# Triangular inverse of a gated delta rule: splitting the copy of a product between VectorE and ScalarE, and replacing a masked subtraction by a predicated copy

### What is the reference?

```python
M = jnp.where(strict, bc[..., :, None] * jnp.exp(diff) * jnp.einsum('nbhtd,nbhsd->nbhts', kc, kc), 0.0)
Tinv = jax.scipy.linalg.solve_triangular(I + M, jnp.broadcast_to(I, M.shape), lower=True)
u0 = jnp.einsum('nbhts,nbhsd->nbhtd', Tinv, bc[..., None] * vc)
```

### What does the change do?

At each level 1 to 5, T1 is copied out with the sign turned and without the mask: the first bank of each c by VectorE, the second by ScalarE. X is then written by a predicated copy of the second product where the level's mask is not zero. ScalarE's order changes: at level l it does the two half copies first, then at most one other item (gate scaling at levels 1 and 2, a first tap at 3 and 5, SiLU at 4), then the projection's copy, then the copies into Y. TensorE waits for both engines' halves (Y of the level before stands ahead of ScalarE's half). The first ScalarE items of a level used to stand behind its Y copies.

```diff
-    A = [("v", g) for g in range(4)] + [("y", l, c) for l in range(TOP) for c in range(C)]
-    A.insert(A.index(("y", 4, 0)), "zs")
+    A = [("v", g) for g in range(4)] + [("y", 0, c) for c in range(C)]
+    for l in range(1, TOP):
+        A += [("t1", l, c) for c in range(C)] + ["zs"] * (l == 2) + [("y", l, c) for c in range(C)]
...
         if n in ("t1", "x") and job[1] < TOP:
-            return vm, job[:3]
+            return (am if n == "t1" and job[3] else vm), job[:3]
...
+        def level_bank(job):
+            return m.bank[:, bank_of(job), 0:PR * N64].rearrange("p (m n) -> p m n", m=PR)
...
                         for c in range(C):
                             pe.wait_ge(vm.sem, vm.after(e, ("t1", l, c)))
-                            pe.wait_ge(am.sem, am.after(e, ("y", l - 1, c)))
+                            pe.wait_ge(am.sem, am.after(e, ("t1", l, c)))
                             x_products(l, c)
...
                     for l in range(TOP):
+                        if l:
+                            for c in range(C):
+                                act.wait_ge(pm.sem, pm.after(e, ("t1", l, c, 1)))
+                                nc.scalar.activation(T1[:, c, 1], level_bank(("t1", l, c, 1)), ACT.Copy,
+                                                     scale=-1.0).then_inc(am.sem, 1)
+                        if l == 1:
+                            scaled_gates(range(NT // 2))
+                        if l == 2:
+                            scaled_gates(range(NT // 2, NT)).then_inc(am.sem, 1)
+                        if more and l in (3, 5):
+                            first_tap(e + 1, 1 - s, {3: 2, 5: 3}[l])
+                        if more and l == 4:
+                            silu(e + 1, 1 - s, 0)
...
-                        if l == 2:
-                            if more:
-                                first_tap(e + 1, 1 - s, 2)
-                            scaled_gates(range(NT // 2))
-                        if l == 3:
-                            scaled_gates(range(NT // 2, NT)).then_inc(am.sem, 1)
-                            if more:
-                                silu(e + 1, 1 - s, 0)
-                        if l == 4 and more:
-                            first_tap(e + 1, 1 - s, 3)
...
                     for l in range(1, TOP):
                         for c in range(C):
-                            t.tensor_tensor(T1[:, c], pair_of(("t1", l, c)),
-                                            masks[:, l, :].unsqueeze(1).unsqueeze(1).to_broadcast([P, 2, PR, N64]),
-                                            ALU.mult).then_inc(vm.sem, 1)
+                            dve.wait_ge(pm.sem, pm.after(e, ("t1", l, c, 0)))
+                            t.tensor_scalar(T1[:, c, 0], level_bank(("t1", l, c, 0)), -1.0, None, ALU.mult).then_inc(vm.sem, 1)
                         for c in range(C):
                             if l == 1:
                                 dve.wait_ge(gm.sem, gm.after(e, ("xi", c)))
                             x = X[:, c].rearrange("p m t n -> p t m n")
-                            t.tensor_tensor(x, x, pair_of(("x", l, c)), ALU.subtract).then_inc(vm.sem, 1)
+                            place = masks[:, l, :].bitcast(mybir.dt.int32).unsqueeze(1).unsqueeze(1).to_broadcast([P, 2, PR, N64])
+                            t.copy_predicated(out=x, mask=place, data=pair_of(("x", l, c))).then_inc(vm.sem, 1)
```

### What does the profiler show before the change?

How to read it: one execution, slowest core, us unless ns; L and a number is a source line. 1 busy time by engine, 2 the same in 40 slices (tenths; PEclk the granted TensorE clock), 3 DMA queues, 4 the chain that set the end, 5 groups by cost and what they waited for, 6 DMA issues and landing times. The chain is left out here.

```text
span 762.9 us, 16561 instructions; the slowest of 8 cores (747.1 to 762.9 us)
## 1 busy us (share of the span) xinstructions
PE 670.9 (88%) x6804; PEld 511.8 (67%) x6804; DVE 436.5 (57%) x935; ACT 338.5 (44%) x779; POOL 186.4 (24%) x189
## 2 busy tenths in 40 slices
PE   2968988898898888899998679999999997878998
PEld 2747776677776777678796355565656696645675
DVE  1678776877968768644354476666566235452111
ACT  2845742347335542422322366666566313452221
POOL 1013004510343005521223033333323101331121
PEclk9999999999999989968879699999999998799999
DMA  6060020303011020814400720000000089001700
GB/s 208 17 214 2 22 93 1 114 2 114 1 48 67 3 85 1 259 35 130 114 1 1 302 71 1 1 1 1 1 1 1 1 286 397 4 1 48 263 0 8
DMA packets 11163, 55.71 MB, mean 73 GB/s; under 512 B 2576, under 2 KB 4240, under 8 KB 6864
## 3 DMA queue, kind: packets, MB, share of 16 engines
q1 hardware_dynamic: 10944, 54.39, 20.8%
q10 hardware_dynamic: 144, 0.26, 0.1%
HBM read 54.46 MB, written 0.13 MB: 72 GB/s over the span
## 5 line engine op out<-in xcount | busy, mean ns | idle before, releaser
L1169 DVE SCALAR_TENSOR_TENSOR dn_ct<-dn_raw,dn_cw,dn_ct 128x256 f32<-128x256 f32 x192 | 88.4, 526 | 1.9 <-ACT dn_ct L988 1.7
L1652 POOL TENSOR_SCALAR mla_prob<-mla_prob,mla_rec 128x1601 f32<-128x1601 f32 x32 | 51.4, 1605 | 120.5 <-DVE mla_rec L1724 120.5
L709 PE MATMUL bank<-xnT,dn_w 128*128 128x256 f32 x256 | 64.6, 405 | 7.4 <-DMA dn_w<-in_dn_w 4.5
L1700 DVE TENSOR_REDUCE mla_nh<-bank 128x1 f32<-128x800 f32 x64 | 60.5, 986 | 11.4 <-PE bank L1582 11.2
L709 PEld LDWEIGHTS bank<-xnT,dn_w 128*128 128x128 f32 x256 | 49.9, 202 | 16.2 <-DMA dn_w<-in_dn_w 4.7
L1582 PE MATMUL bank<-mla_rot,mla_q 64*128 64x400 f32 (+1 forms) x256 | 56.4, 548 | 2.4 <-DVE mla_q L1570 1.6
L1676 ACT ACTIVATE mla_prob<-bank,mla_nm 128x800 f32<-128x800 f32 x32 | 29.8, 930 | 56.7 <-DVE mla_nm L1703 56.7
L1616 PE MATMUL bank<-mla_PT,mla_kv 128*64 128x256 f32 (+1 forms) x416 | 51.1, 386 | 2.0 <-ACT mla_cT L1664 2.0
L1598 PE MATMUL bank<-ident,mla_prob 128*128 128x128 f32 x384 | 48.0, 273 | 2.2 <-DVE mla_PT L1713 2.2
L1133 POOL TENSOR_TENSOR dn_R<-dn_vp,dn_ks 128x512 f32<-128x512 f32 x8 | 10.0, 1267 | 152.6 <-DVE dn_ks L1270 152.6
L1616 PEld LDWEIGHTS bank<-mla_PT,mla_kv 128*64 128x64 f32 (+1 forms) x416 | 28.4, 136 | 27.4 <-issue 11.6
(11 more groups left out here) (278 smaller groups left out, 1403.1 us busy)
## 6 DMA issues: line engine op xcount, KB each, us to landing
moe_ring<-in_m_w SPq DMA_DIRECT2D x16, 1152.0 KB, 15.0
dn_w<-in_dn_w SPq DMA_DIRECT2D x4, 2048.0 KB, 10.2
dn_wz<-in_dn_wz SPq DMA_DIRECT2D x4, 1024.0 KB, 8.1
dn_wo<-in_dn_wo SPq DMA_DIRECT2D x4, 1024.0 KB, 7.8
fold_square<-in_mla_square SPq DMA_DIRECT2D x4, 768.0 KB, 5.2
fold_wide<-in_mla_wide SPq DMA_DIRECT2D x4, 640.0 KB, 4.2
fold_low<-in_mla_low SPq DMA_DIRECT2D x1, 1536.0 KB, 7.2
ffn_gate<-in_f_gate SPq DMA_DIRECT2D x1, 1024.0 KB, 6.1
```

The lines of the kernel that those rows point to most:

```text
L709: last = nc.tensor.matmul(m.bank[:, bank, SEQ * a:SEQ * a + SEQ], w[:, k, 2 * hf + a, HW * ch:HW * ch + HW], m.xnT[:, k, :], start=(k == 0 ...
L1169: t.scalar_tensor_tensor(out=ct[s][:, ch, j], in0=raw[:, ch, j, i:i + SEQ], scalar=cw[s][:, j, ch, i:i + 1], in1=ct[s][:, ch, j], op0=ALU. ...
L1652: self.nc.gpsimd.tensor_scalar(self.prob[:, u % 2, :], self.prob[:, u % 2, :], self.rec[:, u % 2:u % 2 + 1], 1.0, ALU.mult, ALU.mult).then ...
L1700: nc.vector.tensor_reduce(self.nh[:, u % 2, half:half + 1], m.bank[:, 2 * half:2 * half + 2, 0:width], mybir.AxisListType.XY, ALU.max, neg ...
```

### How long did it take before?

| | |
|---|---|
| time, median of 3 runs | 766.98 us (764.87 to 768.34) |
| profiled execution, its own time | 764.65 us |
| span of its slowest core (core 3) | 762.9 us |
| spans of the eight cores | 747.1 to 762.9 us |
| PE, PEld busy on core 3 | 670.9 us (88%), 511.8 us (67%) |
| DVE, ACT, POOL busy | 436.5 us (57%), 338.5 us (44%), 186.4 us (24%) |

### What was predicted before the run?

Inside a level TensorE was taken as the bound but for one short wait. Terms of -0.5 us (levels like 2), +2.1 us (level 1) and -0.5 us (last round) summed to +1.1 us: 768.1 us, range 763.0 to 773.0.

### What happened to the run time?

The edit cost 0.56% of the run time.

The changed kernel takes 771.12 us (median of 20 runs, lowest 767.77) against 766.87 us before (20 runs, lowest 764.44): ratio 1.0056, 95% interval 1.0036 to 1.0077. It is slower by about 4.3 us. Some executions of either kernel are slower because the cores of one die show a lower granted clock, and the ratio leaves them out.

What follows compares the result with a forecast made beforehand.

Steps and rivals of the forecast that it cites:

- Even free copies could save only 0.5 us a level: Inside a level TensorE is the bound; copies costing nothing could save some 0.5 us a level, 20 levels, 10 us.
- At level 2 TensorE starts as before, and only the middle wait goes, 0.0 to 0.1 us: Level 2: TensorE starts at 167.5 as before, middle wait goes; twelve such levels in the first three rounds, -0.5 us.
- At level 1 ScalarE's half copies stand behind both of its copies into Y (X transposed), +0.7 us: Level 1: half copies follow both Y copies, start 162.42, end 162.80, TensorE at 163.0, so +0.7 us.
- So +0.7 in each of three rounds, +2.1 us: Level 1 of three rounds: TensorE's later start costs +0.7 us in each, +2.1 us.
- The predicated copy costs like the subtraction: Write of X on VectorE: priced like the subtraction it replaces; if twice as long, 775 us, chance about 0.15.
- The moved taps, SiLU and scaling lie in idle time: ScalarE's moved items: they lie in its idle time and change nothing.
- The last round gains 0.5 us: Last round, no projection copy right ahead of Y: -0.1 us a level, -0.5 us.
- the likeliest of the three outcomes: Whole kernel: within 0.5% of the time before 0.58, faster by over 0.5% 0.16, slower by over 0.5% 0.26.

### Why was the prediction right in direction and too small?

The main cause: at level 1 of the first three rounds TensorE waits 2.04 us for ScalarE instead of 1.41, and behind that longer wait its clock often falls from 2.4 to 1.2 GHz for the second products and the projection. Level 1 went from 6.28, 6.26 and 6.25 us to 8.43, 6.84 and 7.80 us (rounds 1 to 3, means over the cores), +4.3 us together, of which the wait itself is 0.58 us three times, 1.7 us, and the fallen clock the other 2.5 us. The kernel lost 4.3 us (766.87 to 771.12). Outside level 1 of these rounds gains of 2.1 us and losses of 2.35 us cancel in the one execution traced of each kernel, so the two equal numbers are in part chance. That level 1 is the cause is shown by three changed orders of work: with its split undone alone the kernel took 0.998 of the time before (0.9953 to 1.0008); with the split kept and ScalarE's copies interleaved, so that TensorE waits 1.51 us, 0.9996 (0.9979 to 1.0013); with the split undone and the wait put back by two idle copies on ScalarE, 1.0043 (1.0027 to 1.0059).

- Even free copies could save only 0.5 us a level: right in kind. At level 2 the changed kernel gains 0.19 us of those 0.5.
- At level 2 TensorE starts as before, and only the middle wait goes, 0.0 to 0.1 us: a little too low. ScalarE's half copy ends the wait, as was said, but TensorE started 0.10 us behind it and not 0.2. So it started 0.06 us sooner than before, and its products ran 1.16 us instead of 1.29. Levels 2 to 5 of three rounds gave 1.3 us, where 0.5 was forecast; some 0.4 of it comes from two falls of the clock that only the old kernel had there.
- At level 1 ScalarE's half copies stand behind both of its copies into Y (X transposed), +0.7 us: the mechanism was right and its length nearly so. The start was forecast at 163.0 us and came at 162.91 in the second round (core 7), and there level 1 lost 0.58 us.
- So +0.7 in each of three rounds, +2.1 us: this step failed. It priced a wait of TensorE by its own length. In the first round on all eight cores and in the third on five, the granted clock fell right behind it: the projection took 3.00 us instead of 1.99 and the second products 1.74 instead of 1.16. The step measured +4.3 us. Filling the same wait with products kept the clock at 1.00 in 24 of 24 cases (that kernel still took 1.0103 of the time before: the filler overran, single stops of TensorE stood at other places, and why they did is open), and shortening it to 1.51 us by interleaving ScalarE's items did so too. The trace of the kernel before could have told the price: on core 3, behind a stop of 1.62 us at level 5 of the first round, the clock was 0.50 from 97.3 to 100.7 us and the projection took 3.63 us instead of 1.99. The Trainium skill, page "TensorE: Matmul & The Clock Gate", section "What's actually happening", says that a gate in front of the array halves TensorE's clock according to how busy the engine has been lately. By that rule a longer stretch without work can cost more than itself, and the trace agrees: on core 5 the granted clock was 0.56 from 77.0 to 80.4 us, behind the wait of the first round, and 1.00 there in the kernel before.
- The predicated copy costs like the subtraction: right. It took 0.73 us against 0.68, and alone in the old kernel it made 1.0014 (0.9986 to 1.0042).
- The moved taps, SiLU and scaling lie in idle time: right. They stood behind the half copies, and with all of them moved but level 1 unsplit no loss could be measured.
- The last round gains 0.5 us: 0.86 us in the mean over the cores, but the clock falls there too, in both kernels, so the split of this gain is open.

Open stays the tail of the second round, +1.15 us. The clock fell near its start on 7 of 8 cores of the changed kernel and 6 of 8 of the one with the wait put back, but on 9 of 32 in the kernels without the long wait and without fillers. It doesn't need the fall at level 1: with the wait filled by products, where the clock stayed up at level 1, it fell in that tail on 7 of 8 cores. What brings it was not isolated.

The total of the forecast, 768.1 us, was 3 us short, though within its range; the likeliest of the three outcomes was given as no change, and the ratio came out just past it.

### What carries over to other kernels?

Before a copy is shared between two engines, look at what the second engine has in its queue at each place, above all at the first of a series of levels: at levels 2 to 5 ScalarE was free in time, at level 1 it had both Y copies ahead. Interleave the items by what the waiting engine needs first. And when a wait of TensorE grows, do not price it by its length alone: look in the old kernel's trace, on every core, for the granted clock behind its stops of TensorE, also where they have another cause (here 1.62 us at level 5, with a projection of 3.63 us instead of 1.99 behind it), and count a fall (here 1.3 to 1.6 us a time) as a possible part of the cost.

### What did the runs show of the hardware?

At level 1 TensorE's clock fell behind a wait of 1.99 to 2.35 us in 26 of 48 cases (changed kernel 13 of 24, wait put back 13 of 24), and in none of 96 behind waits of 1.39 to 1.59 us at the same place (the kernel before, level 1 unsplit, predicated copy alone, items interleaved). Behind the same wait of 2.15 us on two cores of one run it fell on one and not on the other, so the length alone does not decide; in the first round it fell on 15 of 16 cores, in the second on 2 of 16. Nor do these lengths hold at other places: at level 5 of the first round the clock fell behind a stop of 1.62 us (kernel before, core 3) and one of 1.08 us (predicated copy alone, core 1), and didn't behind one of 2.29 us (changed kernel, core 1). A fall behind the wait of level 1 cost 1.3 to 1.6 us more.

A predicated copy of 128 x 512 elements from PSUM into SBUF took 0.73 us on VectorE, a sign-turning copy of the same size 0.69 and of half the size 0.42. ScalarE's copy of half the size took 0.40 us, and the next one started 0.27 to 0.28 us after it. With five more products at one place in each of three rounds, single stops of 0.7 to 1.8 us stood at other places of the program.
